# Pairwise interactions: 16 KB pieces with seven of sixteen steps on TensorE, and a head of 24 batches

**Profile.** The page is one execution under the profiler, slowest core; times in us unless marked ns, Lnnn a source line. Parts: engine busy times, 40 slices in busy tenths (PEclk is TensorE's granted clock), DMA queues, the critical chain, the costliest instruction groups (busy, mean ns, idle before and its releaser), DMA issues.

```text
span 334.9 us, 3432 instructions
## 1 busy us (share of the span) xinstructions
PE 283.9 (85%) x1224; PEld 165.8 (50%) x1224; DVE 182.6 (55%) x186; ACT 198.7 (59%) x501; POOL 11.4 (3%) x22
## 2 busy tenths in 40 slices
PE   8999999999999999988789899899898989970000
PEld 6767655555555555544455255455454546630000
DVE  5875666666666666655545556645564645650000
ACT  3666777777777777755655567755575755751000
POOL 6510000000000000000000000000000000000000
PEclk9999999999999999999999699989799897997555
DMA  6999999999999999999999999999999999999997
GB/s 162 388 387 389 406 392 420 417 420 420 422 419 420 417 417 424 421 421 418 417 420 424 421 417 422 419 421 417 420 421 423 419 417 422 423 422 421 418 422 307
DMA packets 23472, 136.35 MB, mean 407 GB/s; under 512 B 2528, under 2 KB 3872, under 8 KB 8096
## 3 DMA queue, kind: packets, MB, share of 16 engines
q1 hardware_dynamic: 23136, 135.88, 99.0%
q10 hardware_dynamic: 320, 0.26, 0.3%
HBM read 1.39 MB, written 134.74 MB: 406 GB/s over the span
## 4 chain that ended last, share of the span: by engine, by line
PE 42%; DMA 40%; SPq 3%; ACT 3%; DVE 2%; issue 0%; ACTq 0%
DMA out_dram<-inter 40%; PE banks L404 31%; PE banks L354 4%; SPq L261 3%; PE banks L396 3%; ACT inter L538 3%; DVE inter L614 1%; PE banks L329 1%; PE banks L458 1%; DVE inter L588 0%; PE banks L358 0%; PE banks L490 0%; PE banks L346 0%; PE banks L336 0%; PE banks L465 0%
## 5 line engine op out<-in xcount | busy, mean ns | idle before, releaser
L538 ACT ACTIVATE inter<-banks,scales 128x256 f32<-128x256 f32 x480 | 187.3, 477 | 93.6 <-PE banks L404 62.4
L404 PE MATMUL banks<-moving,fixed 64*128 64x512 f32 (+1 forms) x992 | 233.8, 607 | 2.3 <-ACT inter L538 2.0
L614 DVE TENSOR_TENSOR inter<-banks,scales 128x1024 f32<-128x1024 f32 x116 | 141.0, 1224 | 106.0 <-PE banks L404 73.0
L404 PEld LDWEIGHTS banks<-moving,fixed 64*128 64x128 f32 x992 | 141.5, 193 | 92.1 <-issue 53.5
L354 PE MATMUL banks<-x_sets,pick 32*128 32x512 f32 x54 | 30.7, 648 | 12.3 <-DVE inter L614 12.3
L354 PEld LDWEIGHTS banks<-x_sets,pick 32*128 32x128 f32 x54 | 7.9, 182 | 32.9 <-DVE inter L614 32.5
L562 DVE TENSOR_TENSOR moving<-banks,vT 128x512 f32<-128x512 f32 (+1 forms) x31 | 20.9, 674 | 3.8 <-PE banks L354 1.4
L513 ACT ACTIVATE inter<-banks 128x512 f32<-128x512 f32 x14 | 7.6, 595 | 5.1 <-PE banks L396 5.1
L588 DVE COPY inter<-banks 128x512 f32<-128x512 f32 x14 | 9.0, 684 | 3.0 <-PE banks L396 2.9
L396 PE MATMUL banks<-sides 32*128 32x256 f32 x112 | 9.9, 400 | 0.0
L396 PEld LDWEIGHTS banks<-sides 32*128 32x128 f32 x112 | 7.4, 191 | 1.6 <-issue 0.7
(11 more groups left out here) (40 smaller groups left out, 21.3 us busy)
## 6 DMA issues: line engine op xcount, KB each, us to landing
out_dram<-inter SPq DMA_DIRECT2D x126, 1024.0 KB, 25.0
out_dram<-inter SPq DMA_DIRECT2D x4, 256.0 KB, 3.6
out_dram<-inter SPq DMA_DIRECT2D x2, 512.0 KB, 4.0
x_rows<-in_r_x_dram SPq DMA_DIRECT2D x1, 512.0 KB, 5.1
out_dram<-linear SPq DMA_DIRECT2D x1, 512.0 KB, 10.8
x_sets<-in_r_x_dram SPq DMA_DIRECT2D x1, 480.0 KB, 6.8
w_rows<-in_L_rec_w_dram ACTq DMA_DIRECT2D x1, 128.0 KB, 5.2
x_pair<-in_r_x_dram ACTq DMA_DIRECT2D x1, 64.0 KB, 2.6
```

The lines of the kernel that those rows point to most:

```text
L404: mm = pe.matmul(pair_at(k, place_of(u, h))[:, n, 0:sets, :].rearrange("p s f -> p (s f)"), fixed[rows, PAIR * u + n, :, :].rearrange("p q ...
L538: move = act.activation(inter[:, slot_of(k), place_in_slot(k, s), 1, t * F:(t + 1) * F], pair_at(k, place_of(u, 1))[:, n, s, :], ACT.Copy, ...
L614: dve.tensor_tensor(inter[:, slot_of(k), :, 0, t * F:(t + PAIR) * F] .rearrange("p s (t f) -> p t s f", t=PAIR), pair_at(k, place_of(u, 0) ...
```

**Starting point.**

| what | value |
| --- | --- |
| time, median of 3 | 336.84 us |
| profiled execution, its own time | 336.65 us |
| its span | 334.9 us |
| PE / DVE / ACT / POOL busy | 85% / 55% / 59% / 3% |
| HBM written | 134.74 MB, 406 GB/s over the span |

**Computes.**

```python
# x: (512, 256) float32, w: (256,), v: (256, 16)
linear = w * x
vv = v @ v.T                                  # 256 x 256
inter = einsum('bi,bj,ij->bij', x, x, vv)     # 512 x 256 x 256, 134 MB
return concatenate([linear, inter.reshape(512, -1)], axis=1)
```

**Modification.** A piece becomes sixteen feature rows (16 KB), and a partition holds one such run of one of eight batches. The last seven of the sixteen rows of a run are made as before by a matmul, now of the full 128 rows, and moved and scaled by ScalarE alone. The first nine are made by VectorE in one instruction each, from the spread x in PSUM, the scale, and rows of `v @ v.T` (`gram`), which TensorE and ScalarE make once, during the head. The slots become eight of 2 MB with one transfer of 2 MB to a set. The head shrinks from eight groups to six, and the five passes after it have one set each. The mask comes from `ident` by a reduction on VectorE instead of selects on GpSimd.

```diff
-    SLOTS = 4
+    SLOTS = 8
...
-    HEADS = 8
+    HEADS = 6
     HEAD_STEPS = FOUR + 1
+    HEAD_STORES = 2
     HEAD_EACH = FOUR // 2
     HEAD_BATCHES = HEADS * FOUR
     PAIRS = FOUR // 2
     HALVED = 1
-    TURN_AT = 3
-    SCALES_AT = (5, 6)
-    LINEAR_AT = 7
+    TURN_AT = 2
+    SCALES_AT = (3, 4)
+    LINEAR_AT = 5
...
-    TILE = 64
-    TILES = P // TILE
-    BLOCK = TILE // K
-    SET = BLOCK * TILES
+    SET = P // K
+    ROWS = B // SET
     SETS = 2
     PER_CHUNK = CHUNK // SET
-    PASSES = [((1, 0),), ((2, 0),)]
-    PASSES += [((1, g), (2, g)) for g in range(1, PER_CHUNK)]
-    PASSES += [((c, g), (c + 1, g)) for c in range(3, CHUNKS - 1, 2) for g in range(PER_CHUNK)]
-    PASSES += [((CHUNKS - 1, g), (CHUNKS - 1, g + 1)) for g in range(0, PER_CHUNK, 2)]
+    PASSES = [((0, PER_CHUNK - 1),)] + [((1, g),) for g in range(PER_CHUNK)]
+    PASSES += [((c, g), (c + 1, g)) for c in range(2, CHUNKS, 2) for g in range(PER_CHUNK)]
     LAST = len(PASSES) - 1
-    RUN = 8
+    RUN = 16
     RUNS = F // RUN
-    STORES = SETS * TILES
-    UNITS = RUN // 2
-    PAIR = 2
+    GRAM_STEPS = 9
+    MADE_STEPS = RUN - GRAM_STEPS
     MID = 4
-    PLACES = UNITS * TILES + 1
     MADE = HEADS * FOUR
     MOVED = HALVED + HEADS * HEAD_EACH
+    GRAM_AT = ((2, 0), (2, 2), (3, 0), (3, 2), (4, 0))
+    GRAM_PAIR = 2
+    GRAM_BANKS = len(GRAM_AT)
+    GRAM_EACH = -(-GRAM_BANKS // FOUR)
...
+        gram_sides = sb("gram_sides", [P, GRAM_EACH, GRAM_PAIR, RUNS, SET])
+        gram = sb("gram", [P, GRAM_STEPS, F])
+        fixed = sb("fixed", [P, MADE_STEPS, RUNS, SET])
+        scales = sb("scales", [P, RUN, ROWS])
         moving = [sb(f"moving{n}", [P, SETS, F]) for n in range(2)]
-        inter = sb("inter", [P, SLOTS, SETS, TILES, RUN * F])
+        inter = sb("inter", [P, SLOTS, RUN * F])
...
+        def gram_bank(n, e):
+            return head_bank(n + 1, 1 + e)
+        def gram_steps(j):
+            e = j % FOUR
+            return slice(e * PAD, (e + 1) * PAD), GRAM_PAIR * j, min(GRAM_PAIR * (j + 1), GRAM_STEPS)
...
+        def set_number(k, s):
+            return sum(len(sets) for sets in PASSES[:k]) + s
+        def slot_of(k, s):
+            return (HEADS // HEAD_STORES + set_number(k, s)) % SLOTS
+        def stores_before(k, s):
+            n = set_number(k, s)
+            return n // SLOTS + (HEAD_STORES if slot_of(k, s) < HEADS // HEAD_STORES else 0)
...
-                for h in range(TILES):
-                    if h == 0:
-                        sp.wait_ge(dve_moved, dve_units(k, UNITS - 1))
-                    else:
-                        sp.wait_ge(act_moved, act_units(k, UNITS - 1))
-                    for s in range(len(sets)):
-                        b = four(k, s, h) * BLOCK
-                        sp.dma_start(inter_out[b:b + BLOCK, :].rearrange("b (q f) -> q b f", q=RUNS),
-                                     inter[:, slot_of(k), place_in_slot(k, s), h, :]).then_inc(stored[slot_of(k)], DMA)
+                sp.wait_ge(act_moved, act_steps(k, MADE_STEPS - 1))
+                for s in range(len(sets)):
+                    sp.wait_ge(dve_filled, set_number(k, s) + 1)
+                    b = eight(k, s) * SET
+                    sp.dma_start(inter_out[b:b + SET, :].rearrange("b (q f) -> q b f", q=RUNS),
+                                 inter[:, slot_of(k, s), :]).then_inc(stored[slot_of(k, s)], DMA)
...
+            for j in range(GRAM_BANKS):
+                rows, t0, t1 = gram_steps(j)
+                if j >= FOUR:
+                    pool.wait_ge(gram_sides_ready, j - FOUR + 1)
+                pool.tensor_copy(gram_sides[rows, j // FOUR, 0:t1 - t0, :, :],
+                                 head_vT[rows, :].rearrange("p (q t a) -> p t q a", t=RUN, a=1)[:, t0:t1, :, :]
+                                 .to_broadcast([PAD, t1 - t0, RUNS, SET])).then_inc(gram_sides_ready, 1)
...
-                               vT[:, :].rearrange("p (q t a) -> p t q a", t=RUN, a=1).to_broadcast([P, RUN, RUNS, BLOCK]),
+                               vT[:, :].rearrange("p (q t a) -> p t q a", t=RUN, a=1)[:, GRAM_STEPS:RUN, :, :]
+                               .to_broadcast([P, MADE_STEPS, RUNS, SET]),
...
+            def make_gram(n, e):
+                j = GRAM_AT.index((n, e))
+                rows, t0, t1 = gram_steps(j)
+                if j == 0:
+                    pe.wait_ge(gram_sides_ready, GRAM_BANKS)
+                if e == 0:
+                    pe.wait_ge(act_moved, act_count(n - 1, 2))
+                else:
+                    pe.wait_ge(head_sides_ready, n + 1)
+                for t in range(t1 - t0):
+                    mm = pe.matmul(gram_bank(n, e)[:, t, :],
+                                   gram_sides[rows, j // FOUR, t, :, :].rearrange("p q c -> p (q c)"), head_vT[rows, :],
+                                   start=True, stop=True)
+                mm.then_inc(gram_made, 1)
+            def make_step(k, a):
+                sets = len(PASSES[k])
+                pe.matmul(STEPS[(k * MADE_STEPS + a) % len(STEPS)][:, 0:sets, :].rearrange("p s f -> p (s f)"),
+                          fixed[:, a, :, :].rearrange("p q c -> p (q c)"),
+                          moving[k % 2][:, 0:sets, :].rearrange("p s f -> p (s f)"),
+                          start=True, stop=True).then_inc(made, 1)
+            def make_first_pass():
+                pe.wait_ge(fixed_ready, 1)
+                pe.wait_ge(sides_ready, 1)
+                pe.wait_ge(dve_moved, dve_count(HEADS - 2, 1))
+                make_step(0, 0)
+                pe.wait_ge(act_moved, act_count(HEADS - 2, 2))
+                make_step(0, 1)
+                pe.wait_ge(dve_moved, dve_count(HEADS - 2, 3))
+                make_step(0, 2)
+                pe.wait_ge(act_moved, act_count(HEADS - 1, 0))
+                make_step(0, 3)
+                pe.wait_ge(dve_moved, dve_count(HEADS - 1, 1))
+                make_step(0, 4)
+                pe.wait_ge(act_moved, act_count(HEADS - 1, 2))
+                make_step(0, 5)
+                pe.wait_ge(dve_moved, dve_count(HEADS - 1, 3))
+                spread_sets(1, SPREADS[1])
+                for a in range(len(STEPS), MADE_STEPS):
+                    pe.wait_ge(act_moved, act_steps(0, a - len(STEPS)))
+                    make_step(0, a)
             def make_pass(k):
...
+                pe.wait_ge(sides_ready, k + 1)
+                for a in range(MADE_STEPS):
+                    pe.wait_ge(act_moved, act_steps(k, a) - len(STEPS))
+                    make_step(k, a)
+                    if a == MID - 1 and k < LAST:
+                        pe.wait_ge(dve_filled, set_number(k, 0))
+                        spread_sets(k + 1, SPREADS[(k + 1) % 2])
...
+                for j, (m, e) in enumerate(GRAM_AT):
+                    if m == n:
+                        rows, t0, t1 = gram_steps(j)
+                        act.wait_ge(gram_made, j + 1)
+                        act.activation(gram[:, t0:t1, :], gram_bank(n, e)[:, 0:t1 - t0, :], ACT.Copy).then_inc(gram_ready, 1)
...
+                for s in range(len(sets)):
+                    if stores_before(k, s) > 0:
+                        if early:
+                            act.wait_ge(early_stored, 4 * DMA)
+                            early = False
+                        act.wait_ge(stored[slot_of(k, s)], stores_before(k, s) * DMA)
+                for a in range(MADE_STEPS):
+                    act.wait_ge(made, MADE + k * MADE_STEPS + a + 1)
+                    t = GRAM_STEPS + a
+                    for s in range(len(sets)):
+                        move = act.activation(inter[:, slot_of(k, s), t * F:(t + 1) * F],
+                                              STEPS[(k * MADE_STEPS + a) % len(STEPS)][:, s, :], ACT.Copy,
+                                              scale=scales[:, t, eight(k, s):eight(k, s) + 1])
                     move.then_inc(act_moved, 1)
...
             dve.wait_ge(scales_ready, len(SCALES_AT))
+            dve.wait_ge(gram_ready, GRAM_BANKS)
             early = True
             for k, sets in enumerate(PASSES):
...
+                for s in range(len(sets)):
+                    if stores_before(k, s) > 0:
+                        if early:
+                            dve.wait_ge(early_stored, 4 * DMA)
+                            early = False
+                        dve.wait_ge(stored[slot_of(k, s)], stores_before(k, s) * DMA)
+                    for t in range(GRAM_STEPS):
+                        if s * GRAM_STEPS + t == len(sets) * GRAM_STEPS // 2 and k < LAST:
+                            dve.wait_ge(spread, k + 2)
+                            make_sides(k + 1, SPREADS[(k + 1) % 2])
+                        fill = dve.scalar_tensor_tensor(inter[:, slot_of(k, s), t * F:(t + 1) * F],
+                                                        SPREADS[k % 2][:, s, :], scales[:, t, eight(k, s):eight(k, s) + 1],
```

(122 more changed lines are left out.)

70 lines of the change are left out of this document (17 added, 53 removed).

**Effect.** The edit cost 1.7% of the run time.

The kernel after takes 343.25 us (median of 4 runs, 340.99 to 348.02), the one before 336.87 us. The run of 348.02 us counts as a slow one and is left out of the ratio; the other three have a median of 342.07 us. The ratio is 1.0168 with a 95% interval of 1.0097 to 1.0238: slower, by 1 to 2.4%. The profiled execution took 344.43 us with a span of 342.6 us.

The account below looks back on a forecast made before the run. Stores were taken to bound the kernel: 336.8 - 4.7 - 0.5 + 1.0 = 332.6 us, taken as 333.3 because the fixed cost may be partly hidden already at 8 KB. Range 331.2 to 337.6 us.

Parts of the forecast that it names:

- Bound by the stores, compute hidden: Whole kernel from 12 us: stores set the time; per two-set pass 9.8 us of stores against VectorE's 8.2 us.
- A 16 KB piece takes 615 ns: Stores of the 61 later sets: 426.5 GB/s instead of 420, minus 4.7 us.
- The 0.5 us for eight batches fewer in 2 KB pieces: Head stores: eight batches (2.1 MB) leave the 2 KB stage, minus 0.5 us.
- That the rate depends on the piece: All stores: per engine 37.8 ns per KB plus 9.5 ns fixed per piece, an estimate from 2 KB and 8 KB pieces.
- Coarser pieces at the end: End of the kernel: the last stores go out in coarser pieces, plus 0.3 us.
- A tight start: First 16 KB store: head batches last until about 24 us, first filled set due at 22 to 24, plus 0.7 us.
- a slow fused multiply: VectorE passes: multiply of 500 ns or more, 9.7 us or more per pass, about 340 us; slower by over 0.5%: 0.13.

**Why the prediction was wrong.**

The forecast was 333.3 us and faster; the kernel became slower by 1.7% (interval 1.0 to 2.4%), at 343.25 us against 336.87.

The main cause is the way in which the new stores spread the 128 source partitions over the 16 transfer engines. The kernel before stored to a target of 32 steps of four batches, the one after stores to 16 steps of eight. With 16 steps the sixteen engines, when they start together, run at half rate, which fits pairs of them meeting on one path out of SBUF. In a kernel of stores alone the same 16 KB pieces from the same partitions started at 213 GB/s with 16 steps and at 422 GB/s with 32 steps. Sixteen readers on every eighth partition stayed near 200 GB/s for good, with packets of 1,271 to 1,281 ns, and on every seventh the median packet took 615 ns. That shows that the sharing is at the source. With 16 steps to other addresses the slow stretch stayed as slow (250 GB/s). With the target alone changed to 32 steps (from the second set on) the changed kernel took 338.54 us. That is 0.2 to 0.5% above the kernel before, and 3.7 us (1.1%) below the changed kernel by the means of the runs, 338.8 against 342.5.

It costs twice. The stores start at half rate and climb only as the engines drift apart (6.6 us lost between 24 and 60 us by the two traces). Then the engines stay apart, the slowest lands 8.4 us behind the first, and the last store ends with most engines idle (4.2 us). With the target of 32 steps the last landings were 4.7 us apart.

Step by step:

- Bound by the stores, compute hidden: right from 24 us on. The DMA share stayed near 1 until 330 us (of the kernel before the forecast read 1.01 to 1.05 to the end; it was 0.99 once and 0.19 in the last 3 us, which changes nothing), and VectorE's multiply took 401 ns where 418 were forecast.
- A 16 KB piece takes 615 ns, so 426.5 GB/s, worked out from 2 KB and 8 KB pieces: right, 611 ns and 427 GB/s, worth 4.4 us (4.7 forecast). The 0.5 us for eight batches fewer in 2 KB pieces were not measured apart.
- **That the rate depends on the piece, and on nothing else, was the step that failed.** It was taken from a kernel whose engines hardly met (23 of its 15,367 packets of 8 KB took over 500 ns). The diff changed the target from `q=32` over four batches to `q=16` over eight, and no term of the sum was given to it. The traces have 6.6 us lost in the slow stretch and 4.2 us at the end, against 5.2 us that the forecast took off. The same diff took `linear` from 128 to 64 source partitions, and its 1 KB pieces went from 48 to 78 ns, 0.8 us that no term had either (a part of the 6.6); that this is the same sharing is likely and was not tried alone.
- Coarser pieces at the end, plus 0.3 us: 4.2 us, through the drift of the engines. With 16 KB pieces to 32 steps the same reckoning gives 2.0 us.
- A tight start, plus 0.7 us: 1.5 us by 24 us. The queue ran short at 20 to 24 us (share 0.86; 1.04 before). In the head TensorE also makes the gram rows and ScalarE copies them, which is the likely reason. With the longer head put back the time stayed at 344.67 us and the gap with it, so the length of the head was not what cost.
- The strongest way to a slower kernel was named as a slow fused multiply, 340 us. The kernel did get slower, but not in that way: the slow stretch is as slow with no engine computing.

How the time would come out with every store on 32 steps was not tried. The one store that had kept its 16 steps cost 4 to 5 us, so an estimate is 333.5 to 334.5 us. No run splits the 1.5 us of the start. Which engine reads which partitions is inferred from the patterns that were fast and slow, since the trace does not name them.

**What to carry to other kernels.**

When a store's access pattern changes, look at what its outermost dimension gives to each transfer engine before the size of the pieces: the same bytes from the same 128 partitions started at 213 or at 422 GB/s. The number of steps is not the whole of it: `linear` went out with 64 steps from 64 partitions, and its pieces took 1.6 times as long as from 128. A DMA share near 1 with a low rate was contention here and not a lack of work, and the durations of packets (611 ns or its double) told the two apart. Engines that had drifted apart cost a second time at the end of the kernel, so a slow start that heals by itself is not over.

**What the runs showed of the hardware.**

- Transfer engines can halve each other by the choice of source partitions alone: from every eighth partition the 16 KB packets took 1,278 ns in the median instead of 611.
- The pairs drift free without help in stores with 16 steps: about 30 us from rest with 2 MB stores, about 10 us with 1 MB stores in 8 KB pieces. The landings of a store then stay 4.8 to 4.9 us and 2.2 to 2.4 us apart, about the time of one engine's eight pieces (4.9 and 2.5 us). How far the two of a pair have to be apart is not shown.
- Larger pieces still pay when nothing collides: a median of 88 ns for 2 KB, 314 ns for 8 KB and 615 ns for 16 KB in stores alone. In long stretches that is 380, 420 and, in the kernels with 16 KB pieces, 427 GB/s.
- The spread of landings that the drift leaves does not heal while the queue is full: 5.3 us at 60 us became 8.4 us at the end of the kernel.
